# Block scales in PSUM, VectorE's passes in another order, low parts of transposed blocks by TensorE and ScalarE

### What does this kernel compute?

```python
# layer 0: attention to the context (scores over 512 features), then a block-quantised feed-forward
x = x + tanh(g_xattn[0]) * L0_xattn(ctx, ctx, layernorm(x))
x = x + tanh(g_ffn[0]) * L0_ffn(layernorm(x), w_gate, w_up, w_down)
# layer 1: attention with projections, then a dense layer with experts
x = x + tanh(g_xattn[1]) * L1_xattn(layernorm(x), ctx, ctx, mask, wq, wk, wv, wo)
x = x + tanh(g_ffn[1]) * L1_ffn(layernorm(x), W_base, b_base, W_router, b_router, lora_A, lora_B)

def mx_quant(x, mbits):            # blocks of 32, shared exponent; weights: mbits = 1
    scale = exp2(floor(log2(amax_of_block)) - 2)
    return clip(round_to_step(x / scale), -max_norm, max_norm) * scale
```

### What was edited?

- Block maxima and scales of the weight tiles are written to unused columns of PSUM banks in place of two SBUF tiles; the inverse scale stays in SBUF.
- VectorE's passes of a step stand in another order: the row maximum first, the last pass on a weight tile (`to_weights`) one step later, the rounding (`off_grid`) at the end of the step. `to_units` and `magnitudes` wait for the rounding in place of that last pass.
- The low part of a transposed block is formed in PSUM: TensorE multiplies the high part by minus the identity and adds that to the transposed block; ScalarE copies what is left. This holds for 8 context blocks and 8 blocks of x in the first stage and 8 in the second, where it comes one step later.
- TensorE's product of the normalised row (`sim_n`) with the context stands behind the value projection in place of ahead of it.

```diff
+                last = pe.matmul(bank_ap[:, c * P:(c + 1) * P], src_ap[:, c * P:(c + 1) * P], ident, start=c == 0, stop=c == C - 1,
+                                 is_transpose=True)
+            return last
+
+        def less_high(pe, bank_ap, hi_ap):
+
+            return pe.matmul(bank_ap[:, :], minus[:, :], hi_ap, start=False, stop=True, skip_group_check=True)
         def product3(pe, out_ap, lhs, rhs, start=True, stop=True):
...
             act.activation(dst, src, ACT.Identity, bias=rn[:, slot, 1:2], scale=rn[:, slot, 0:1]).then_inc(s_applied, 1)
...
+                w_exp = [bank_ap.rearrange("p (a n) -> p a n", a=3) for bank_ap in (
+                    bw[1][:, :].bitcast(F32)[:, 0:3 * NB], bs[:, 0:3 * NB])]
+
+                def w_scales(t):
+
+                    return w_exp[t >= IC][:, t % 3, :]
+
...
                     def to_units(t):
                         pool.wait_ge(s_wsc, t + 1)
-                        need(pool, s_wq, t - 1)
+                        need(pool, s_wr, t - 1)
                         pool.tensor_tensor(w_view(w_u[:, t % 2, :], t), w_view(w_raw[:, t % 3, :], t),
                                            scale_view(w_rs[:, t % 3, :], t), ALU.mult).then_inc(s_wu, 1)
...
+                    act.activation(minus[:, :], ident, ACT.Copy, scale=-1.0).then_inc(s_minus, 1)
...
+                    def x_lo(b):
+                        act.wait_ge(s_xrem, b + 1)
+                        act.activation(xb_lo[:, :, :], by_chunk(bt[:, :]), ACT.Copy).then_inc(s_xlo, 1)
+
...
                     magnitudes(0)
+                    def split_ctx_lo(b):
+                        act.wait_ge(s_ctrem, b + 1)
+                        act.activation(xT_lo[:, :, b * P:(b + 1) * P], by_chunk(b_ctx[b % 4][:, :]), ACT.Copy).then_inc(s_ctlo, 1)
+
                     for t in range(STEPS):
                         if t < 2:
                             for b in range(4 * t, 4 * t + 4):
                                 split_ctx(b)
+                            for b in range(4 * t, 4 * t + 4):
+                                split_ctx_lo(b)
...
                             need(act, s_kt2, u)
                             act.activation(k_swap[0:64, :], b_k[u % 2][64:128, :], ACT.Copy)
                             act.activation(k_swap[64:128, :], b_k[u % 2][0:64, :], ACT.Copy).then_inc(s_kswap, 1)
+                            if 0 <= t - 1 < B:
+                                x_lo(t - 1)
                             act.wait_ge(s_vmm, u + 1)
                             need(act, s_vst, 16 * u)
                             act.activation(v_out[:, :], b_v(u)[:, :], ACT.Copy).then_inc(s_vev, 1)
...
-                    def split_ctx_lo(b):
-                        dve.wait_ge(s_cthi, b + 1)
-                        toks = slice(b * P, (b + 1) * P)
-                        dve.tensor_tensor(xT_lo[:, :, toks], by_chunk(b_ctx[b % 4][:, :]), xT_hi[:, :, toks].bitcast(F32),
-                                          ALU.subtract).then_inc(s_ctlo, 1)
-
...
                     def block_max(t):
                         r, n = tile_rows(t), blocks_of(t)
                         dve.wait_ge(s_wraw[t % 3], 32 * (t // 3 + 1))
                         need(dve, s_wsc, t)
-                        amax_at[0] = mark(dve.tensor_reduce(w_amax[0:r, 0:n], w_view(w_raw[:, t % 3, :], t), AX_X, ALU.max,
+                        need(dve, s_wq, t - 2)
+                        amax_at[0] = mark(dve.tensor_reduce(w_scales(t)[0:r, 0:n], w_view(w_raw[:, t % 3, :], t), AX_X, ALU.max,
                                                             apply_absolute_value=True))
                     def exponents(t):
                         r, n = tile_rows(t), blocks_of(t)
                         dve.wait_ge(s_dve, amax_at[0])
-                        need(dve, s_wq, t - 2)
-                        return mark(dve.tensor_scalar(w_s[0:r, t % 3, 0:n].bitcast(I32), w_amax[0:r, 0:n].bitcast(I32),
-                                                      EXP_BITS, None, ALU.bitwise_and))
+                        bits = w_scales(t)[0:r, 0:n].bitcast(I32)
+                        return mark(dve.tensor_scalar(bits, bits, EXP_BITS, None, ALU.bitwise_and))
                     def scale(t, at):
-                        e = w_s[0:tile_rows(t), t % 3, 0:blocks_of(t)]
+                        e = w_scales(t)[0:tile_rows(t), 0:blocks_of(t)]
                         dve.wait_ge(s_dve, at)
                         return mark(dve.tensor_scalar(e, e, TINY, 0.25, ALU.max, ALU.mult))
...
                         r, n = tile_rows(t), blocks_of(t)
                         dve.wait_ge(s_dve, at)
-                        dve.tensor_scalar(w_rs[0:r, t % 3, 0:n].bitcast(I32), w_s[0:r, t % 3, 0:n].bitcast(I32),
+                        dve.tensor_scalar(w_rs[0:r, t % 3, 0:n].bitcast(I32), w_scales(t)[0:r, 0:n].bitcast(I32),
                                           -1.0, INV_BITS, ALU.mult, ALU.add).then_inc(s_wsc, 1)
                     def grid(t):
...
                         r, n = tile_rows(t), blocks_of(t) * BLK
                         m = w_m[0:r, t % 2, 0:n]
                         dve.wait_ge(s_wabs, t + 1)
-                        a = mark(dve.tensor_scalar(m, m, 1.5 * GRID, None, ALU.max))
-                        if t + 2 < NT:
-                            block_max(t + 2)
-                        return a
+                        return mark(dve.tensor_scalar(m, m, 1.5 * GRID, None, ALU.max))
                     def onto_grid(t, a):
                         r, n = tile_rows(t), blocks_of(t) * BLK
...
                         r, n = tile_rows(t), blocks_of(t) * BLK
                         dve.wait_ge(s_dve, a)
                         need(dve, s_wT, t - 1)
-                        rounded_at[0] = mark(dve.tensor_tensor(w_q[0:r, t % 2, 0:n], w_u[0:r, t % 2, 0:n], w_m[0:r, t % 2, 0:n],
-                                                               ALU.subtract))
-                        return rounded_at[0]
-
-                    def to_weights(t, a):
+                        dve.tensor_tensor(w_q[0:r, t % 2, 0:n], w_u[0:r, t % 2, 0:n], w_m[0:r, t % 2, 0:n],
+                                          ALU.subtract).then_inc(s_wr, 1)
+
+                    def to_weights(t):
                         u = w_view(w_q[:, t % 2, :], t)
-                        dve.wait_ge(s_dve, a)
-                        dve.scalar_tensor_tensor(u, u, 6.0, scale_view(w_s[:, t % 3, :], t), ALU.min,
+                        dve.wait_ge(s_wr, t + 1)
+                        dve.scalar_tensor_tensor(u, u, 6.0, scale_view(w_scales(t), t), ALU.min,
                                                  ALU.mult).then_inc(s_wq, 1)
-                    rounded_at = [0]
                     for t in (0, 1):
                         block_max(t)
                         inverse_scale(t, scale(t, exponents(t)))
...
                         if t < B:
                             dve.wait_ge(s_x[t], 16)
                             ln_stats(dve, x_res[:, t, :])
+                        if 0 <= b2 < B:
+
+                            dve.wait_ge(s_sim, b2 + 1)
+                            link(dve, dve.tensor_reduce(sm[:, 0:1], bs[:, 0:P], AX_X, ALU.max))
+                            dve.tensor_scalar(sm[:, 1:2], sm[:, 0:1], -L0_SCALE, None, ALU.mult).then_inc(s_max, 1)
+                        if 0 <= w - 1 < NT:
+                            to_weights(w - 1)
+                        if 0 <= w < NT - 2:
+                            block_max(w + 2)
                         if 0 <= w < NT:
                             a = grid(w)
-                        if 0 <= b2 < B:
-
-                            dve.wait_ge(s_sim, b2 + 1)
-                            c = mark(dve.tensor_reduce(sm[:, 0:1], bs[:, 0:P], AX_X, ALU.max))
-                        if 0 <= w < NT:
-                            a = onto_grid(w, a)
-                        if 0 <= b2 < B:
-                            dve.wait_ge(s_dve, c)
-                            dve.tensor_scalar(sm[:, 1:2], sm[:, 0:1], -L0_SCALE, None, ALU.mult).then_inc(s_max, 1)
                         if 0 <= w < NT - 2:
                             e = exponents(w + 2)
                         if 0 <= b3 < B:
...
                             dve.wait_ge(s_tg, 1)
                             dve.scalar_tensor_tensor(x_res[:, b3, :], bo[:, :], tg[:, 0:1], x_res[:, b3, :],
                                                      ALU.mult, ALU.add).then_inc(s_res, 1)
-                        if 0 <= w < NT:
-                            a = off_grid(w, a)
                         if 0 <= w < NT - 2:
                             e = scale(w + 2, e)
+                        if 0 <= w < NT:
+                            a = onto_grid(w, a)
                         if 0 <= b2 < B:
                             dve.wait_ge(s_exp, b2 + 1)
                             c = mark(dve.reciprocal(sm[:, 3:4], sm[:, 2:3]))
-                        if 0 <= w < NT:
```

(88 more changed lines are left out.)

### Where does the old version spend its time?

One profiled execution on the slowest core, in us unless ns is written; L12 is line 12 of the kernel. 1 busy time (PEld: TensorE's weight loads), 2 busy tenths in 40 slices (PEclk: granted clock), 3 DMA queues, 4 the chain that ended last, 5 costly groups with the idle time before them and its releaser, 6 DMA issues.

```text
span 868.9 us, 12534 instructions
## 1 busy us (share of the span) xinstructions
PE 761.8 (88%) x3880; PEld 604.2 (70%) x3888; DVE 661.1 (76%) x1226; ACT 453.3 (52%) x1143; POOL 330.3 (38%) x298
## 2 busy tenths in 40 slices
PE   2678889765677867999999999999999999998998
PEld 1556667552333546888888888888888888887875
DVE  5998879975798855777877777877777777767755
ACT  2555444543344355666656656656656656654520
POOL 2444456543666645322333332233333223324320
PEclk9999999787998997999999999999999999999999
DMA  8633233116000002310310302103103102200002
GB/s 296 209 120 109 92 114 113 49 73 218 0 1 1 1 0 74 110 37 2 110 37 18 103 24 78 42 24 84 48 12 104 32 10 61 49 1 1 1 1 97
DMA packets 52235, 55.62 MB, mean 64 GB/s; under 512 B 7576, under 2 KB 33304, under 8 KB 52192
## 3 DMA queue, kind: packets, MB, share of 16 engines
q1 hardware_dynamic: 52192, 55.09, 20.5%
HBM read 44.59 MB, written 10.49 MB: 63 GB/s over the span
## 4 chain that ended last, share of the span: by engine, by line
PE 58%; DVE 2%; ACT 1%; issue 1%; POOL 0%; POOLq 0%; ACTq 0%; DVEq 0%
PE c_o L170 7%; PE c_o L169 7%; PE c_o L168 7%; PE c_q L168 7%; PE c_q L170 7%; PE c_q L169 7%; PE c_s L1525 6%; PE c_pt L1532 3%; PE c_ot L168 2%; PE c_ot L170 2%; PE c_ot L169 2%; PE c_o L1653 0%; DVE stats L198 0%; DVE x_res L1393 0%; PE c_q L1606 0%
## 5 line engine op out<-in xcount | busy, mean ns | idle before, releaser
L1233 POOL TENSOR_TENSOR pn<-pr,rinv 128x512 f32<-128x512 f32 x64 | 66.6, 1040 | 327.9 <-DVE rinv L1374 327.9
L1279 ACT ACTIVATE pr<-sc_m,nmax 128x128 f32<-128x128 f32 x256 | 99.7, 391 | 84.0 <-DVE nmax L1369 84.0
L168 PE MATMUL c_o<-wo_hi,oT_hi 128*128 128x512 f32 x256 | 102.0, 398 | 2.1 <-DVE oT_lo L1388 2.1
L170 PE MATMUL c_o<-wo_hi,oT_lo 128*128 128x512 f32 x256 | 102.3, 400 | 0.0
L169 PE MATMUL c_o<-wo_lo,oT_hi 128*128 128x512 f32 x256 | 101.7, 397 | 0.0
L168 PE MATMUL c_q<-xT_hi,split 128*128 128x512 f32 x240 | 100.8, 420 | 0.0
L170 PE MATMUL c_q<-xT_hi,split 128*128 128x512 f32 x240 | 95.3, 397 | 0.0
L169 PE MATMUL c_q<-xT_lo,split 128*128 128x512 f32 x240 | 94.2, 393 | 0.0
L151 DVE TENSOR_TENSOR r_cos<-c_q,tab 128x512 f32<-128x512 f32 x60 | 41.5, 691 | 63.0 <-ACT r_swap L141 63.0
L146 POOL TENSOR_TENSOR r_sin<-r_swap,tab 128x512 f32<-128x512 f32 x64 | 82.7, 1292 | 9.3 <-ACT r_swap L141 8.6
L1297 ACT ACTIVATE oT_hi<-c_ot 128x512 fp32r<-128x512 f32 x64 | 38.3, 598 | 88.8 <-PE c_ot L170 88.7
(11 more groups left out here) (266 smaller groups left out, 1959.5 us busy)
## 6 DMA issues: line engine op xcount, KB each, us to landing
raw<-in_L_xattn_wq_dram SPq DMA_DIRECT2D x32, 256.0 KB, 4.8
wo_raw<-in_L_xattn_wo_dram SPq DMA_DIRECT2D x28, 256.0 KB, 2.7
kt_scratch<-k_rot SPq DMA_DIRECT2D x16, 256.0 KB, 2.1
v_scratch<-v_out SPq DMA_DIRECT2D x16, 256.0 KB, 2.3
raw<-kt_scratch SPq DMA_DIRECT2D x8, 512.0 KB, 3.7
raw<-v_scratch SPq DMA_DIRECT2D x8, 512.0 KB, 4.9
raw<-in_L_ffn_w_down_dram SPq DMA_DIRECT2D x8, 344.0 KB, 3.8
raw<-in_L_ffn_w_gate_dram SPq DMA_DIRECT2D x10, 256.0 KB, 4.1
```

Of the source, the lines that this page charges most:

```text
L168: pe.matmul(out_ap, lhs[0], rhs[0], start=start, stop=False)
L170: return pe.matmul(out_ap, lhs[1], rhs[0], start=False, stop=stop)
L1233: pool.tensor_tensor(pn[:, :, :], pr[:, :, :], rinv[:, :].unsqueeze(2).broadcast_to([P, R, S]), ALU.mult).then_inc(s_nrm, 1)
L1279: last = act.activation(pr[:, h, :], sc_m[:, h, :], ACT.Exp, bias=nmax[:, 1, h:h + 1], scale=L1_SCALE, accum_out=rsum[:, h:h + 1])
```

### How long did it take before?

| | before |
|---|---|
| median of 3 runs | 869.21 us (867.5 to 870.46) |
| profiled execution, its own time | 870.99 us |
| its span | 868.9 us |
| TensorE matmul busy | 761.8 us (88%) |
| VectorE busy | 661.1 us (76%) |
| ScalarE busy | 453.3 us (52%) |
| GpSimd busy | 330.3 us (38%) |

### What was predicted before the run?

VectorE's own work was taken to set the softmax step; 9.6 us from eight steps, some 2 us from scale passes and 2 us from feed-forward sum to about 13.5 us, giving 856 us, 845 to 869 in 8 of 10 cases.

### What happened to the run time?

The edit saved 1.5% of the run time.

| | before | after |
|---|---|---|
| median, runs beside each other (4 of each) | 869.75 us | 856.07 us (855.72 to 856.8) |
| ratio | | 0.9848, 95% interval 0.9828 to 0.9868 |
| span of the profiled execution | 868.9 us | 854.1 us |
| TensorE's first product of the second stage | 199.06 us | 185.61 us |
| TensorE's first product of the third stage | 325.43 us | 312.38 us |

A forecast was written before the change was run, and what follows sets the result against it.

The forecast's parts named there:

- the largest term: First stage, softmax loop: 1.2 us for each of eight steps, 9.6 us.
- TensorE no longer stands for the normalised row, VectorE's own passes set the step: Softmax loop: value projection no longer waits for that row; most of VectorE's 2.54 us stand goes; 9.6 us over eight steps.
- 7 to 8 us from row maximum to normalised row: Softmax loop: VectorE's passes between the two would take 7 to 8 us instead of 5.6.
- The low part goes from VectorE, 0.68 us a step: Softmax loop: VectorE's own work loses the low part, 0.68 us a step, within the 1.2 us taken per step.
- The context's low parts: nothing net: First stage: eight low parts leave VectorE, but ScalarE must copy them ahead of splits the first projection awaits; nothing net.
- Scale passes of 43 columns: 2 us: Small scale passes, 753 ns against about 170 for 32 columns: in PSUM four tiles save some 2 us.
- Feed-forward stage: 2 us: VectorE loses 8 times 682 ns there but waits for TensorE and ScalarE in turn: 2 us saved.
- The prediction's rival: Softmax loop with weight passes and ScalarE's 24 starting-chain copies outweigh shorter passes, 0.5 us in 18 steps: 877 us; slower 0.14.

### Why was the prediction right, and where it was not?

The time was right: 856 us predicted, 856.07 measured. That it agrees so closely is luck: the softmax steps gave 7.3 us more than forecast, and this was used up by 3.1 us lost at the start, 2.5 us that the later steps did not give, and 2 us that the feed-forward stage did not. The runs found the mechanism of the largest term only in part where the prediction put it.

The main cause is a shorter step of the first stage while the softmax runs. Measured between the same rotation product of successive steps, seven steps took 79.2 us before and 67.5 us after, and the next step 15.9 and 10.7 us: 16.9 us. Three pieces of the change make that step together. (1) TensorE's product of the normalised row with the context stands behind the value projection. Put back ahead of it, with all the rest of the change in place, the kernel took 874.08 us, 18 us more than with the whole change and more than the kernel before. (2) VectorE's new order keeps passes with two SBUF operands away from GpSimd's scaling of a weight tile; the pass onto the grid fell from a mean of 1983 ns to 1213 ns. It is the smallest of the three: in the old order, with all the rest of the change, the kernel took 859.43 us, 3.4 us more. (3) The block scales are in PSUM, so the weights' last pass, which the new order puts beside GpSimd, has one SBUF operand: it took 1211 ns, against 2035 ns with the scales in SBUF. With order and place but scales in SBUF (low parts on VectorE) the kernel took 872.63 us, and 857.87 us with them in PSUM. Alone, only the place was tried: in the kernel before it gave 864.62 us, 0.6% faster. So the pieces do not add up: what one is worth hangs on the others. On the way that was measured, the place brings 869.57 to 864.62 us, scales in PSUM and moved low parts bring that to 859.43, and the new order to 856.07. TensorE's granted clock rose in the seven steps from 0.96 to 1.00; it is not what made them short, as with the place alone they took 75.05 us at 0.91.

Point by point:

- **TensorE no longer stands for the normalised row, VectorE's own passes set the step.** The first half is confirmed: TensorE's wait fell from 15.6 us to 0.6 us. The second is not shown: in the seven steps TensorE's matmuls are busy 65.18 of 67.46 us and VectorE 62.70, and no run tells which of the two sets the step. VectorE's stand for the scores went only in part, from 7.0 to 3.2 us in these steps, and a new one of 3.7 us stands ahead of the first. The term was mis-sized: 9.6 us over eight steps were forecast, and the steps gave 16.9 us.
- **7 to 8 us from row maximum to normalised row.** Wrong: 5.4 us in most steps, about as before. With the scales in SBUF it was near 8 us in three of eight steps, those in which the weights' last pass took 2.7 to 2.9 us, and 5.3 to 6.1 in the others. The prediction says nothing of VectorE's order deciding which passes meet GpSimd, nor of the place of the scales letting one of them run beside it.
- **The low part goes from VectorE, 0.68 us a step.** It went, but is worth little: with all low parts back on VectorE the kernel took 857.87 us, less than 2 us more, with intervals that overlap (ratio 0.9857 to 0.9889 against 0.9828 to 0.9868).
- **The context's low parts: nothing net.** Wrong by 2 to 3 us: the first step's mark came at 42.96 us, 3.1 us later than before, and at 40.94 us with the low parts on VectorE. ScalarE's copies of the context's low parts push its later work back by 1.7 us, and the first scores, which TensorE runs ahead of its first key projection, wait for ScalarE's low part of x as well. The projection starts at 37.24 us, in place of 34.74 before and 34.62 with the low parts on VectorE. The rest of the delay lies within that projection.
- **Scale passes of 43 columns: 2 us.** Their busy time fell further: the first from 753 to 197 ns, the others from 446 and 444 to 206 and 194 ns, 4.2 us on four tiles. The reason was another: in the kernel before, three of these twelve passes took 1.25 to 2.49 us beside a GpSimd pass and the others 0.17 or 0.18. With the new order and the scales in SBUF they have means of 174 to 184 ns, so there it does not take PSUM. And the gain did not arrive: the steps after the softmax took 59.0 us against 58.5: the new order hands TensorE each weight tile a step later, and it waited 13.2 us for the weights' last pass. In the old order of passes, with the rest of the change, those steps took 54.4 us; the granted clock was 0.94 there against 0.86, and how much of the difference is the clock was not separated.
- **Feed-forward stage: 2 us.** Not seen: from TensorE's first product of this stage to that of the next it took 126.4 us before and 126.8 after. Over all seven traces it took 126.4 to 127.4 us with the low parts on VectorE and 125.1 to 126.8 with them on TensorE and ScalarE: some 1 us on the average, within the spread. VectorE lost 5.5 us of low parts there; it waited for TensorE, ScalarE and GpSimd in turn, so most of that work was not on the path.
- **The way to a slower time.** The prediction's rival, a softmax loop with the weight passes in it, did not come with the change, but it is what the kernel does without piece (1): 874.08 us, VectorE standing 19.9 us for the scores. (Its 0.5 us in 18 steps make 878 us, not 877.) The low parts' cost on the starting chain was real, at 2 to 3 us.

Why the passes stretch: in the traces a VectorE pass with two SBUF operands that begins during GpSimd's 1.92 us pass ends 1.07 us behind GpSimd's (with 2.38 and 2.86 us on record), while one with its second operand in PSUM (1.21 us) and a reduction from SBUF into PSUM (1.23 us) keep their length beside it. The last pass with its scales in PSUM takes 1.21 us even where it begins 0.84 us behind GpSimd's start (47.23 and 46.39 us, after the change). The Trainium skill's page "SBUF — State Buffer", section "Who interferes with whom", says that a VectorE instruction with two SBUF inputs contends with a GpSimd instruction that reads SBUF, and that the one issued second blocks fully; the traces agree (2.86 us for a pass of 1.21 us). Passes with one SBUF operand can stretch too: `grid`, on one bf16 tile, took 0.42 us in one step of after (70.34 us) and 0.97 us in the next (78.72 us), where it ended 0.28 us behind GpSimd's pass. What was not separated: how the gain of the PSUM scales and of the low parts divides in the old order of passes.

### What carries over to other kernels?

When an in-order engine has a short product that waits for a long loop, put independent work ahead of it: here that place was worth 5 us alone and 18 us under the new order. Where VectorE and GpSimd run side by side, look at each VectorE pass's shortest and mean time; where one's mean is far above its shortest, lay its long ones beside GpSimd's timeline. If they end with a GpSimd pass or a little behind it, another place in the order or a second operand in PSUM can give the time back. Judge the pieces of such a change together: two of them (order and place, scales in SBUF) were slower than the kernel before, and all three were faster.

### What did the runs show of the hardware?

A wait for GpSimd is not shown as idle time: the VectorE pass simply is longer in the records (2.86 us for 1.21), and a small scale pass too (2.49 us in place of 0.17 for 43 columns, ending 0.04 us behind GpSimd's pass). A group's mean hides it: 753 ns for those four passes. Which side waits depends on which began first: in the kernel with order and place alone a GpSimd pass of one column (0.19 us elsewhere) took 0.72 us when it came during VectorE's pass with two SBUF operands at 80.50 us. The granted clock of TensorE between 60 and 100 us went from 0.93 to 1.00 as its busy time there rose from 31.30 to 39.01 us.
